# Cross-attention in eight batches: queries and keys regrouped by permuted head pairs, new prologue, another order inside a batch

## The chip, the core and the metric

The kernel runs on one core of one Trainium2 chip. The metric is device time in microseconds (us): the median of three runs for the kernel before. One more execution was profiled; all rows shown come from it.

## The reference

Image-prompted cross-attention: one set of queries, two sets of keys (112 text tokens, 8 image tokens with a mask from boxes), two softmaxes, one output projection and a residual. B, S, D = 8, 256, 320; 20 heads of 16 dimensions; context of 120 tokens of 512 values.

```python
text, ip_h = encoder_hidden_states[:, :end_pos], encoder_hidden_states[:, end_pos:]   # 112 and 8 tokens
q = _split_heads(hidden_states @ w_q, HEADS)
k = _split_heads(text @ w_k, HEADS);    v = _split_heads(text @ w_v, HEADS)
out_text = _merge_heads(_sdpa(q, k, v))
mask_ip = _ip_mask(bbox, B, S, hidden_states.dtype)          # 0 or -10000, from the boxes
k_ip = _split_heads(ip_h @ w_k_ip, HEADS);  v_ip = _split_heads(ip_h @ w_v_ip, HEADS)
out_ip = _merge_heads(_sdpa(q, k_ip, v_ip, mask=mask_ip))
out = (out_text + IP_SCALE * out_ip) @ w_out + b_out + hidden_states
```

## The kernel before, in words

All products run in fp32r on numbers split into a high and a low half (ACT casts the high half, DVE or POOL subtracts for the low one), so each product is two or three matmuls (helper `three`, L380). The engines' programs are written out by hand and synchronised with counting semaphores; nothing but the order in the code sets the order of the work.

The scores need the 16 dimensions of a head as contraction rows, stacked three times (high x high, high x low, low x high) to 96 rows. The projections yield queries and keys in another layout, so both go through DRAM (`q_dram`, `k_dram`): `store_queries` (L277) and `store_keys` (L324) write them, `queries` (L284) and `keys` (L268) read them back into `qs[k]` and `ks[k]`, two buffers used in turn. Keys are loaded in rows of 480 bytes by block, part (pairs 0 to 5, 6 to 9) and head of a pair; queries in rows of 1 KB. All these transfers are issued by SP, one after the other. The softmax shift (four rows below the 96) goes into `qs` by two transfers issued by ACT (`shifts`, L752).

Main loop, one step b for each batch, with c = b+1:
- `score_a(c, n)` (L449), n = 0 to 9: scores of the next batch with queries as rows, into two `a_bank`s. DVE reads each (`read_a`, L943 and L946): the maximum of the text keys and the image scores plus mask. They are called A0 to A9 in the text.
- `transpose_max(c)` turns the maxima; ACT and DVE split them (`high_shift`, `low_shift`) and they go to `qs` as the shift of batch c.
- `score_b(b, p)` (L475), p = 0 to 9 (B0 to B9): scores with keys as rows, shifted, into two `b_bank`s; ACT takes the exponential (`probabilities`, L764). The next but one needs the bank free.
- `text_out(b, part)` (L506): probabilities times values, in three parts; ACT copies them (`copy_text`), `queries_first` (L514) turns them, DVE normalises (`all_heads`, L982 and L984) into `on_q`.
- `transpose_ip(b)` (L489) turns the image probabilities; ACT and DVE split them into `pip` (`high_ip`, `low_ip`).
- `outputs(b-1)` (L533 and L380) turns `on_q` and adds the image part; ACT and DVE split it (`high_out`, `low_out`) into `on_h`, `on_l`; `project_out(b-1, t)` (L380) is the output projection, in two halves, into the `spare` banks; DVE adds the residual, SP stores.
- `project_q(b+3)` projects the queries three batches ahead, into the same `spare` banks.

Ahead of the loop the prologue loads and splits the weights and the context, projects all keys and values, stores the keys, and prepares queries and scores for the first batches. The order of a step on PE before is A0, A1, B0, B1, outputs, A2, transpose_ip, A3, B2, projection half 0, A4, B3, A5, B4, projection half 1 (b up to 4), and so on; transpose_ip waits for the `spare` banks, projection half 0 for `pip` out of them.

Of the kernel before, what the change touches and what calls it, by code (L numbers as in the profile page):

```python
# [84 lines left out]

def build(nc, xT, x, ctxT, ctx_ipT, bbox, wq, wk, wv, wk_ip, wv_ip, w_out, b_out, consts, out):
    ctx = ExitStack()
    with ctx:
# [3 lines left out]
        def sem(name):  # L92
# [6 lines left out]
        q_dram = nc.dram_tensor("q_dram", (2, 2, DP // 32, 32, S), F32, kind="Internal").ap()  # L99

# [10 lines left out]
        vt = sb("vt", [TEXT, B, VB])  # L111
# [14 lines left out]
        late = sb("late", [P, 4 * B * KEYS])  # L126
# [3 lines left out]
        kc_more = sb("kc_more", [P, 2, B * KEYS])  # L130
        kc = [late[:, n * B * KEYS:(n + 1) * B * KEYS] for n in range(4)] + [kc_more[:, n] for n in range(2)]
        kc = [t.bitcast(F32R).rearrange("p (b n) -> p b n", b=B) for t in kc]
        kc_h, kc_l = kc[0:XC], kc[XC:]
# [10 lines left out]
        qs = [sb("qs0", [P, PAIRS, S], F32R),  # L144
              key_w_flat[:, 2 * CC * DP:2 * CC * DP + PAIRS * S].rearrange("p (a n) -> p a n", a=PAIRS)]
        ks = [sb("ks0", [P, PAIRS, 2, KEYS], F32R),
              key_w_flat[:, 0:PAIRS * 2 * KEYS].rearrange("p (a s n) -> p a s n", a=PAIRS, s=2)]
# [37 lines left out]
        zeroed, ones_set, mask_ready, mask_step = (sem(n) for n in ("zeroed", "ones_set", "mask_ready", "mask_step"))  # L185
        k_ready, kh_done, kl_done, k_stored = (sem(n) for n in ("k_ready", "kh_done", "kl_done", "k_stored"))
# [19 lines left out]
        for j in range(CC):  # L206
            splits.append((wk_ctx_in[j], 32, wk_h[:, j, :], wk_l[:, j, :], w_raw[:, 0, j, :]))
            splits.append((wk_ctx_in[j], 32, ctx_h[:, j, :], ctx_l[:, j, :], ctx_raw[:, j, :]))
        splits.append((kip_in, 32, cip_h[:], cip_l[:], cip_raw[:]))
        splits.append((kip_in, 32, wkip_h[:], wkip_l[:], w_raw[:, 1]))  # L210
        K_SPLIT = len(splits)

        splits.append((wq_in, 16, wq_h[:], wq_l[:], w_raw[:, 0, 0:XC, :]))
        Q_SPLIT = len(splits)
        splits.append((wv_in, 16, wv_h[:], wv_l[:], w_raw[:, 1, :, 0:D]))
        V_SPLIT = len(splits)
        splits.append((vip_w_in, 16, wkip_h[:, :, 0:D], wkip_l[:, :, 0:D], ctx_raw[:, :, 0:D]))
        VIP_SPLIT = len(splits)
# [989 lines left out]
```

## Time and profile before

| | us |
|---|---|
| median of 3 runs | 234.65 (233.48 to 235.96) |
| the profiled execution, its time | 231.58 |
| the profiled execution, its span | 229.5 |

The span goes from the first to the last instruction. Busy times of PE (matmuls) and PEld (weight loads) overlap. The granted TensorE clock has two levels, 1.00 (2.4 GHz) and 0.50 (1.2 GHz); a figure between them is a mean over a stretch.

### The profile page before, as it was taken

How to read it: one execution, taken by the hardware profiler on the slowest of the kernel's cores; microseconds unless marked ns; L12 is line 12 of the kernel's file. 1: busy time of each engine (PE TensorE's matmuls, PEld its weight loads, DVE VectorE, ACT ScalarE, POOL GpSimd, SP SyncE). 2: the span in 40 equal slices, each digit the busy share in tenths (PEclk: the TensorE clock that was granted, in tenths of full speed). 3: DMA queues.
4: the chain of work that ended last, by engine and by line, in shares of the span. 5: the costliest groups of instructions: out<-in, count | busy, mean ns of one | idle time of the engine just before them, and what ended most of it. 6: DMA issues, size and time to landing. Idle time of an engine off the chain costs nothing.

```text
span 229.5 us, 4034 instructions
## 1 busy us (share of the span) xinstructions
PE 186.4 (81%) x1416; PEld 157.9 (69%) x1416; DVE 137.7 (60%) x318; ACT 108.9 (47%) x218; POOL 65.8 (29%) x65
## 2 busy tenths in 40 slices
PE   0699999893779928899699969968996996999794
PEld 0699999792766618768587766857776665767563
DVE  0779896454196133773865778387576658654342
ACT  3663672223175222475545547554553555355640
POOL 9012061001407040084037107402822026016120
PEclk9999999998597975899999999999998899799999
DMA  6999154969588669337907662693684176003011
GB/s 220 375 357 299 68 182 113 267 139 269 126 297 211 173 162 235 117 69 188 320 12 161 188 226 57 163 261 107 153 210 148 30 178 171 1 4 96 25 57 57
DMA packets 35267, 37.26 MB, mean 162 GB/s; under 512 B 11184, under 2 KB 32432, under 8 KB 35120
## 3 DMA queue, kind: packets, MB, share of 16 engines
q1 hardware_dynamic: 34896, 36.68, 55.9%
q10 hardware_dynamic: 352, 0.33, 0.5%
q8 instruction: 11, 0.18, 0.4%
q14 instruction: 8, 0.07, 0.1%
HBM read 25.22 MB, written 11.45 MB: 160 GB/s over the span
## 4 chain that ended last, share of the span: by engine, by line
PE 49%; DMA 15%; DVE 12%; SPq 11%; ACT 7%; issue 4%; ACTq 0%; DVEq 0%
PE spare L380 16%; PE t_banks L506 7%; DMA q_dram<-q_l 7%; SPq L268 5%; PE b_bank L475 5%; PE t_banks L380 4%; PE a_bank L449 4%; PE t_banks L514 3%; DVE pip L880 3%; DVE ctx_hl L880 3%; PE t_banks L533 3%; PE a_bank L380 3%; SPq L284 2%; PE b_bank L380 2%; DVE late L984 2%
## 5 line engine op out<-in xcount | busy, mean ns | idle before, releaser
L764 ACT ACTIVATE raw<-b_bank 112x512 f32<-112x512 f32 x76 | 43.4, 600 | 52.1 <-PE b_bank L475 51.6
L943 DVE TENSOR_REDUCE negmax<-a_bank 128x4 f32<-128x448 f32 x80 | 49.7, 621 | 21.6 <-PE a_bank L449 20.6
L1094 POOL TENSOR_TENSOR x_l<-x_raw,x_h 128x768 fp32r<-128x768 f32 x8 | 15.9, 1993 | 84.8 <-ACT x_h L713 84.8
L380 PE MATMUL spare<-wo_h,ctx_hl 128*128 128x320 f32 x80 | 21.7, 340 | 12.9 <-DVE pip L880 12.8
L380 PEld LDWEIGHTS spare<-wo_h,ctx_hl 128*128 128x128 f32 x80 | 14.6, 199 | 16.1 <-DVE pip L880 14.3
L506 PE MATMUL t_banks<-raw,vt 112*32 112x256 f32 x312 | 22.3, 397 | 1.2 <-ACT raw L764 1.2
L449 PE MATMUL a_bank<-ks,qs 96*128 96x240 f32 x80 | 16.8, 311 | 3.8 <-DMA qs<-q_dram 2.9
L380 PE MATMUL spare<-x_l,wq_h 128*128 128x256 f32 x72 | 19.9, 291 | 0.0
L449 PE MATMUL a_bank<-key_w 96*128 96x240 f32 x80 | 17.9, 315 | 2.0 <-DVE ips L946 1.2
L449 PEld LDWEIGHTS a_bank<-ks,qs 96*128 96x128 f32 x80 | 13.1, 208 | 6.6 <-DMA qs<-q_dram 3.5
L380 PE MATMUL spare<-x_h,wq_h 128*128 128x256 f32 x48 | 14.6, 305 | 3.6 <-POOL x_l L1094 3.6
L475 PE MATMUL b_bank<-qs,ks 100*112 100x256 f32 x80 | 16.7, 300 | 0.8 <-DMA qs<-shift 0.5
L449 PEld LDWEIGHTS a_bank<-key_w 96*128 96x128 f32 x80 | 13.0, 205 | 5.7 <-ACT raw L764 4.3
L784 ACT COPY late<-t_banks 128x512 f32<-128x512 f32 (+1 forms) x23 | 11.9, 519 | 10.1 <-DVE shift L880 6.8
L1137 POOL TENSOR_TENSOR xb<-late,bias 128x640 f32<-128x640 f32 x8 | 12.4, 1551 | 12.9 <-DMA late<-x 7.0
L962 DVE TENSOR_REDUCE ipz<-ipe 128x40 f32<-128x320 f32 x8 | 3.9, 486 | 20.2 <-ACT ipe L758 20.2
L380 PE MATMUL spare<-wo_l,ctx_hl 128*128 128x320 f32 x48 | 15.6, 325 | 0.0
L475 PE MATMUL b_bank<-key_w 100*112 100x256 f32 x72 | 14.5, 298 | 0.2 <-ACT raw L764 0.2
L380 PEld LDWEIGHTS spare<-x_l,wq_h 128*128 128x128 f32 x72 | 14.6, 202 | 0.0
L946 DVE TENSOR_TENSOR ips<-a_bank,mask 128x32 f32<-128x32 f32 x80 | 14.4, 180 | 0.0
L514 PE MATMUL t_banks<-con,late 128*128 128x128 f32 x70 | 11.2, 296 | 3.9 <-ACT late L784 3.8
L380 PE MATMUL spare<-x_h,wq_l 128*128 128x256 f32 x48 | 14.0, 292 | 0.0
(131 smaller groups left out, 414.9 us busy)
## 6 DMA issues: line engine op xcount, KB each, us to landing
x_raw<-xT SPq DMA_DIRECT2D x8, 384.0 KB, 4.7
q_dram<-q_h SPq DMA_DIRECT2D x8, 384.0 KB, 4.6
q_dram<-q_l SPq DMA_DIRECT2D x8, 384.0 KB, 5.0
late<-x SPq DMA_DIRECT2D x8, 320.0 KB, 4.8
qs<-q_dram SPq DMA_DIRECT2D x12, 192.0 KB, 3.4
key_w<-q_dram SPq DMA_DIRECT2D x12, 192.0 KB, 3.5
out<-late SPq DMA_DIRECT2D x7, 320.0 KB, 2.6
raw<-ctxT SPq DMA_DIRECT2D x4, 448.0 KB, 5.6
```

Of the source, the lines that this page charges most:

```text
L380: mm = pe.matmul(out_ap, lhsT, rhs, start=start and n == 0, stop=stop and n == len(products) - 1, **more)
L449: mm = pe.matmul(a_bank[n % 2][:, 2 * KEYS * p:2 * KEYS * (p + 1)], qs[k][0:STACK, 2 * g + p, t * P:(t + 1) * P], ks[k][0:STACK, 2 * g + p ...
L475: mm = pe.matmul(banks[p % len(banks)][0:TEXT, S * ab:S * ab + S], ks[k][0:STACK + SHIFT, p, ab, 0:TEXT], qs[k][0:STACK + SHIFT, p, :], st ...
L506: mm = pe.matmul(bk[32 * j:32 * j + 32, S * (g % 2):S * (g % 2) + S], vt[:, b, h * VW:h * VW + 32], probs[:, h // 2, S * (h % 2):S * (h % ...
L514: return pe.matmul(bk[:, at:at + P], tsb[:, g, t * P:(t + 1) * P], con[:, HEADS_FIRST:HEADS_FIRST + P], is_transpose=True, start=True, sto ...
L764: nc.scalar.activation(probs[:, p, :], b_banks(b)[p % len(b_banks(b))][0:TEXT, :], ACT.Exp, scale=SCALE).then_inc(p_done, 1)
L784: copy(tsb[:, 2 * part:2 * part + n, :], src[:, 0:S * n].rearrange("p (g n) -> p g n", g=n)).then_inc(t_copied, 1)
L880: sub = lambda o, a, b: nc.vector.tensor_tensor(o, a, b, ALU.subtract)
L943: nc.vector.tensor_reduce(negmax[:, t, :, 2 * g:2 * g + 2].rearrange("p a q -> p q a"), s[:, :, 0:TEXT].rearrange("p (q a) n -> p q a n", ...
L946: nc.vector.tensor_tensor(ips[:, t, heads, :], s[:, :, TEXT:KEYS], mask[:, t, c, :].unsqueeze(1).to_broadcast([P, GROUP, IP]), ALU.add).th ...
L1094: sub = lambda o, a, b: nc.gpsimd.tensor_tensor(o, a, b, ALU.subtract)
L1137: nc.gpsimd.tensor_tensor(xb[:], x_res[:], bias[:].unsqueeze(1).to_broadcast([P, QT, D]), ALU.add).then_inc(xb_done, 1)
```

## The change

Everything is computed as before. What differs:
- **Layout.** The host permutes the columns of wq, wk and wk_ip (`column_order`) so that partition (ab, d, j) of chunk m holds dimension d of one head of one pair. `q_dram` and `k_dram` hold the three stacked blocks in order, so that one transfer reads a part of the queries (96 rows) and two read a part of the keys (48 rows each). The stores write the high half of queries and of keys twice.
- **Issues.** The shift transfers go from ACT's queue to SP's, at the end of SP's step, behind the second part of keys and queries.
- **Step.** The outputs of batch b-1 come first, then A0, A1, B0, B1; A and B of the same number go together; `transpose_ip(b)` is at the end of step b, into the `b_bank`s; `project_q` is cut in two around `queries_first`. ACT and DVE follow; the outputs are released in two parts with all matmuls of chunks 0 and 1 first.
- **Prologue.** x and wq come earlier, wq and wv into `vt`'s room; query projection 0 stands between the key products; the keys of batch 0 and of batch 1 are stored as soon as half of the key chunks are done, the other six after the keys of batch 1 are loaded; the rows of ones are made once and copied by a transfer; the values' projection is spread around the scores of batch 0.

```diff
+def column_order():
+    order = []
+    for m in range(XC):
+        for ab in range(2):
+            for d in range(DH):
+                for j in range(4):
+                    if j < 2:
+                        order.append(DH * (2 * (XC * j + m) + ab) + d)
+                    elif m < 2:
+                        order.append(DH * (2 * (2 * XC + 2 * (j - 2) + m) + ab) + d)
+                    else:
+                        order.append(D)
+    return order
...
-        k_dram = nc.dram_tensor("k_dram", (2, PAIRS, 2, DH, B, KEYS), F32, kind="Internal").ap()
+        k_dram = nc.dram_tensor("k_dram", (B, 2, 3, DH, 4, XC, KEYS), F32, kind="Internal").ap()
+        q_dram = nc.dram_tensor("q_dram", (2, 2, 3, DH, 4, XC, S), F32, kind="Internal").ap()
...
+            def keys(c, k, part):
                 for ab in range(2):
-                    r = 32 * blk + DH * ab
-                    sp.dma_start(ks[k][r:r + DH, pairs, ab, :].bitcast(F32),
-                                 k_dram[blk % 2, pairs, ab, :, c, :].rearrange("p d n -> d p n")).then_inc(ks_in[part], 16)
+                    rows = slice(3 * DH * ab, 3 * DH * (ab + 1))
+                    sp.dma_start(pairs_of(ks[k][rows, ab], part),
+                                 rows_of(k_dram[c, ab].rearrange("b d j m n -> (b d) j m n"), part)
+                                 ).then_inc(ks_in[part], 16)
...
-                for part, (done, tile) in enumerate(((qh_done, q_h), (ql_done, q_l))):
+                for done, tile, blocks in ((qh_done, q_h, slice(0, 3, 2)), (ql_done, q_l, slice(1, 2))):
                     sp.wait_ge(done, 2 * (c + 1))
-                    sp.dma_start(q_dram[k, part].rearrange("(m j) r n -> (j r) m n", m=XC),
-                                 tile[:].bitcast(F32)).then_inc(q_stored, 16)
+                    for ab in range(2):
+                        src = tile[64 * ab:64 * ab + 64].rearrange("p m n -> p (m n)").bitcast(F32)
+                        dst = q_dram[k, ab, blocks].rearrange("b d j m n -> (d j) b (m n)")
+                        sp.dma_start(dst, src.unsqueeze(1).to_broadcast(list(dst.shape))).then_inc(q_stored, 16)
...
+            def queries(c, k, part):
+                sp.wait_ge(q_stored, 16 * 4 * (c + 1))
+                sp.dma_start(pairs_of(qs[k][0:STACK], part),
+                             rows_of(q_dram[k].rearrange("a b d j m n -> (a b d) j m n"), part)).then_inc(qs_in[part], 16)
...
+            def step(b, k):
+                if exists(b + 2):
+                    store_queries(b + 2, k)
+                if exists(b + 4):
+                    load_x(b + 4)
+                if b == 0:
+                    sp.wait_ge(va_ready, B)
+                    sp.wait_ge(vipn_stored, 16)
+                    load_vr(slice(0, 1), vr_first_in)
+                    load_vr(slice(1, B), vr_in)
+                residual(b)
+                if exists(b + 2):
+                    sp.wait_ge(b_ready, PAIRS * b + EARLY)
+                    keys(b + 2, k, 0)
+                    queries(b + 2, k, 0)
+                if exists(b - 1):
+                    store(b - 1)
+                if exists(b + 2):
+                    sp.wait_ge(b_ready, PAIRS * (b + 1))
+                    keys(b + 2, k, 1)
+                    queries(b + 2, k, 1)
+                if exists(b + 1):
+                    shifts(b + 1, 1 - k)
...
+            store_queries(0, 0)
+            load_x(2)
+            for part in range(2):
+                queries(0, 0, part)
+            sp.wait_ge(kh_done, 4)
+            sp.wait_ge(kl_done, 4)
+            store_keys(slice(0, 1), k_stored[0])
+            store_keys(slice(1, 2), k_stored[1])
...
+                keys(0, 0, part)
+            sp.wait_ge(zeroed, 5)
+            sp.wait_ge(marked, 2)
+            sp.dma_start(ks[1][STACK:STACK + SHIFT].rearrange("r s a n -> r (s a n)").bitcast(F32),
+                         ks[0][STACK:STACK + SHIFT].rearrange("r s a n -> r (s a n)").bitcast(F32)).then_inc(marks_in, 16)
+            store_queries(1, 1)
+            load_x(3)
...
+                keys(1, 1, part)
+            sp.wait_ge(kh_done, 7)
+            sp.wait_ge(kl_done, 7)
+            store_keys(slice(2, B), k_stored[2])
+            sp.wait_ge(vipn_done, 1)
+            for part in range(2):
+                sp.wait_ge(qs_in[part], 16)
+                queries(1, 1, part)
+            sp.dma_start(vip_dram.rearrange("k b n -> (k b) n"), vipn[:]).then_inc(vipn_stored, 16)
+            shifts(0, 0)
...
+                if exists(b - 1):
+                    outputs(b - 1)
                 score_a(c, 1 - k, 0)
                 score_a(c, 1 - k, 1)
...
                 score_b(b, k, 0)
                 score_b(b, k, 1)
-                if exists(b - 1):
-                    outputs(b - 1)
-                score_a(c, 1 - k, 2)
-                transpose_ip(b)
-                both(2, 3)
-                if exists(b - 1):
-                    pe.wait_ge(pil_done, 2 * (b + 1))
-                    project_out(b - 1, 0)
...
+                both(2)
+                both(3)
+                out_half(0)
+                both(4)
+                both(5)
                 text_out(b, 0)
-                both(6, 7)
-                both(7, 8)
-                both(8, 9)
...
+                both(6)
+                out_half(1)
+                both(7)
+                both(8)
+                both(9)
+                text_out(b, 1)
                 transpose_max(c)
+                text_out(b, 2)
+                pe.wait_ge(p_done, PAIRS * (b + 1))
+                transpose_ip(b, b_bank)
...
+                    project_q(b + 3, [0])
                 queries_first(b)
+                if exists(b + 3):
+                    project_q(b + 3, [1, 2])
```

## Rows read from the trace of the kernel before

**Rows 1.** The page: span, and busy time of each engine.

```profile
span 229.5 us, 4034 instructions
PE 186.4 (81%) x1416; PEld 157.9 (69%) x1416; DVE 137.7 (60%) x318; ACT 108.9 (47%) x218; POOL 65.8 (29%) x65
```

**Rows 2.** Stretches by batch: length; busy PE, PEld, DVE, ACT, POOL; clock, DMA share, GB/s.

```profile
63.52:87.05 23.53, 16.30 (x124) 12.04 (x123) 12.04 (x31) 10.58 (x22) 7.11 (x7) 0.85 0.78 209
87.05:108.60 21.55, 20.18 (x151) 17.14 (x152) 12.52 (x32) 11.01 (x23) 6.92 (x7) 0.85 0.58 152
...
128.83:149.05 20.22, 17.12 (x152) 14.16 (x152) 13.66 (x34) 10.91 (x23) 7.12 (x8) 1.00 0.57 161
...
169.30:189.40 20.10, 16.81 (x131) 13.23 (x130) 13.34 (x34) 9.18 (x19) 4.04 (x7) 0.92 0.50 135
189.40:208.60 19.20, 16.11 (x126) 12.83 (x126) 12.50 (x33) 9.29 (x19) 5.09 (x6) 0.91 0.19 52
208.60:229.50 20.90, 15.53 (x131) 12.15 (x129) 8.12 (x19) 9.46 (x20) 5.56 (x6) 1.00 0.19 64
```

**Rows 3.** The chain that ended last: start, length, what.

```profile
69.66 12.37 DMA q_dram<-q_l
...
185.96 4.00 DMA qs<-shift
```

**Rows 4.** PE timeline of the steady batch from 128.7 to 148.9 us.

```profile
128.67 0.69 PE L449 MATMUL a_bank<-ks,qs 96*128 96x240 f32 x4
...
130.37 0.85 PE L533 MATMUL t_banks<-con,late 128*128 128x128 f32 x6 [0.54 <-DVE late L984]
...
131.99 0.82 PE L489 MATMUL spare<-con,ipp 128*64 128x128 f32 x6
132.57 0.47 PE L449 MATMUL a_bank<-ks,qs 96*128 96x240 f32 x2
...
135.34 0.41 PE L380 MATMUL spare<-wo_h,ctx_hl 128*128 128x320 f32 x1 [2.07 <-DVE pip L880]
...
136.62 0.39 PE L449 MATMUL a_bank<-ks,qs 96*128 96x240 f32 x2
...
137.07 0.39 PE L449 MATMUL a_bank<-ks,qs 96*128 96x240 f32 x2
...
139.27 1.07 PE L506 MATMUL t_banks<-raw,vt 112*32 112x256 f32 x16
140.27 0.49 PE L449 MATMUL a_bank<-ks,qs 96*128 96x240 f32 x2
...
143.99 0.38 PE L459 MATMUL a_bank<-con,negmax 128*20 128x128 f32 x2
...
147.03 0.64 PE L506 MATMUL t_banks<-raw,vt 112*32 112x256 f32 x8
147.60 1.53 PE L514 MATMUL t_banks<-con,late 128*128 128x128 f32 x10
148.89 0.70 PE L449 MATMUL a_bank<-key_w 96*128 96x240 f32 x4
```

**Rows 5.** Groups by line and form in that batch: count, busy us, mean ns.

```profile
L943 DVE TENSOR_REDUCE negmax<-a_bank 128x4 f32<-128x448 f32 x10 | 6.2, 621 | 1.9 <-PE a_bank L449 1.8
L764 ACT ACTIVATE raw<-b_bank 112x512 f32<-112x512 f32 x10 | 5.7, 600 | 6.9 <-PE b_bank L475 6.8
```

**Rows 6.** PE timeline of the prologue.

```profile
36.24 0.46 PE L380 MATMUL spare<-key_w,cip_h 128*128 128x320 f32 x2
...
39.76 0.28 PE L380 MATMUL spare<-x_h,wq_h 128*128 128x256 f32 x1
...
43.86 0.72 PE L449 MATMUL a_bank<-ks,qs 96*128 96x240 f32 x4 [1.11 <-DMA qs<-q_dram]
...
58.70 0.55 PE L380 MATMUL spare<-x_h,wq_h 128*128 128x256 f32 x1 [3.60 <-POOL x_l L1094]
```

**Rows 7.** DVE timeline of the prologue, the rows of ones.

```profile
33.64 3.01 DVE L1071 CAST ks<-con 4x1200 fp32r<-4x1200 f32 x2
```

More of the change, by code:

```diff
@@ L287, in store, with shifts @@
+            def shifts(c, k):
+                for r, done, rows in ((STACK, sh_done, shift_h), (STACK + 2, sl_done, shift_l)):
+                    sp.wait_ge(done, c + 1)
+                    sp.dma_start(qs[k][r:r + 2, :, :].bitcast(F32), rows.bitcast(F32)).then_inc(shift_in, 16)
             def store(b):
@@ L679, in _ @@
                 project_v(b)
-            pe.wait_ge(ql_done, 2)
-            image_values()
-            project_v(3)
-            pe.wait_ge(vipn_done, 1)
-            project_q(1)
-            for n in range(2 * GROUPS):
-                score_a(0, 0, n)
-                if n % 2 and n < 8:
-                    project_v(4 + n // 2)
+            fill = [lambda: project_v(3), image_values, lambda: project_v(4), lambda: project_v(5), lambda: project_v(6)]
+            for g in range(GROUPS):
+                score_a(0, 0, 2 * g)
+                score_a(0, 0, 2 * g + 1)
+                if g == 1:
+                    pe.wait_ge(ql_done, 4)
+                fill[g]()
             pe.wait_ge(con_in, 16)
             transpose_max(0)
-            pe.wait_ge(ql_done, 4)
+            pe.wait_ge(vipn_done, 1)
             project_q(2)
-            pe.wait_ge(va_done, B)
-            pe.wait_ge(low, len(splits))
-            pe.wait_ge(ones_set, 4)
+            project_v(7)
             every_step(pe, step)
@@ L874, in _ @@
             high_q(2, 1)
+            copy_v(B - 1)
+            split_x(3)
             every_step(act, step)
@@ L885, in split @@
                 sub(lo, raw, hi).then_inc(low, 1)
-            for n in range(K_SPLIT):
-                split(n)
-            dve.wait_ge(con_in, 16)
-            dve.wait_ge(box_in, 16)
             steps = 0
@@ L925, in _ @@
-            split(VIP_SPLIT - 1)
-            dve.wait_ge(mask_ready, QT)
+                    for m in range(XC):
+                        dve.wait_ge(kh_done, XC * half + m + 2)
+                        sub(kc_l[:, b4, m, 0:TEXT], bank[2 * m + half][:, 0:448].rearrange("p (b n) -> p b n", b=4),
+                            kc_h[:, b4, m, 0:TEXT]).then_inc(kl_done, 1)
             def low_q(c, part):
@@ L1019, in step @@
                     low_out(b - 1)
-                read_a(c, 2)
-                low_ip(b)
-                read_a(c, 3)
-                read_a(c, 4)
+                for n in range(2, 5):
+                    read_a(c, n)
                 if exists(b - 1):
@@ L1026, in step @@
                 read_a(c, 5)
-                if exists(b - 1) and exists(b + 3):
+                read_a(c, 6)
+                if exists(b - 1):
                     add_residual(b - 1, 1)
-                for n in range(6, 2 * GROUPS):
+                for n in range(7, 2 * GROUPS):
                     read_a(c, n)
@@ L1143, in step @@
                 image_values(b)
-                if exists(b + 3):
-                    residual(b)
+                residual(b)
                 if exists(b + 1):
```

488 lines of the change are left out of this document (220 added, 268 removed).

## The prediction

> **What bounds the kernel now.** I read the page first, for the span and the busy shares: PE works in 81% of the span [rows 1]. That alone doesn't say that PE is the bound, so the next view is the table of stretches, one for each batch [rows 2]. The reader is to see three parts in it. Everything ahead of 63.5 us is the prologue. Then batch 0 takes 23.5 us and batch 1 21.6 us, at granted clocks of 0.85. Then comes a steady state of 20.2 us with PE busy for 17.1 of it, DVE for 13.7 and ACT for 10.9, the DMA engines at 0.57. Batches 5 and 6, which project no more queries, still take 20.1 and 19.2 us, and the last one 20.9. So PE leads, but it waits for about 3 us in each steady batch, and no other engine is full.
>
> The chain of waits tells why the start is slow: one store of q_l takes 12.37 us to land [rows 3], from 69.7 to 82.0, and the query loads of batch 2 can be issued only then; batch 1 begins at 87.05. The PE timeline of one steady batch [rows 4] shows where the 3 us go: PE waits for `on_q` ahead of the outputs (idle 0.54 us by the row), and 2.07 us for the low half of `pip` ahead of the output projection. These two stand in every steady batch.
>
> **The steady batch, worked out.** I take the length of each PE block from the starts of rows [rows 4]: a pair of score_a and score_b 137.07-136.62 = 0.45, ten of them 4.5; outputs, from 130.37 to 131.99 less the half pair 0.23 between them, 1.39; output projection 136.62-135.34 = 1.28, two halves 2.5; text_out 140.27-139.27 = 1.00 twice and 147.60-147.03 = 0.57; transpose_max 0.38; transpose_ip 132.57-131.99 = 0.58; project_q from 144.37 (143.99+0.38) to 147.03 = 2.66; queries_first to the next batch 148.89-147.60 = 1.29. Together 15.87 us. The batch takes 20.2, so 4.35 us are gaps: ahead of the outputs 0.8 (130.37-128.67 less two pairs), ahead of the projection 2.3 (135.34-132.57 less a pair), and the rest, 1.25, lies between pairs, where PE waits for an exponential (600 ns each) or a DVE read (621 ns for the maximum) [rows 5].
>
> After the change the order is: outputs, A0 A1, B0 B1, pairs 2 and 3, projection half 0, pairs 4 and 5, text 0, pair 6, projection half 1, pairs 7 to 9, text 1, transpose_max, text 2, transpose_ip, a third of project_q, queries_first, two thirds of project_q.
> - The 2.3 us go: transpose_ip moves to the end of the batch before, so `pip` is made under project_q and queries_first, and the projection needs only on_l. On DVE on_l stands behind read_a 0 and 1: A0 ends 1.39+0.23 = 1.6 us into the batch, two reads of some 0.7 each and the subtraction make it ready near 3.7, by my estimate, and PE gets there near 3.9 (1.39, four pairs, the stalls of the third point). No wait, but also only 0.2 us of cover.
> - The 0.8 us ahead of the outputs: from the end of queries_first (128.67, where A0 starts) to the start of the outputs (130.37) DVE and its latencies take 1.70 us [rows 4]. Now two thirds of project_q lie there, 2/3 of 2.66 = 1.77. Just covered, in batches that project queries.
> - The outputs ahead of the score products are not free: exponential 0 can start only when B0 is there, 1.39+0.45+0.23 = 2.1 us into the batch, and ACT is slow to come to it (split_x, high_out first). B2 waits for it, B3 for the next: about 0.4 + 0.5, taken as 0.95 us (bounds: 0, if the exponentials catch up; 1.4, the whole of the outputs' time).
> - The 1.25 us between pairs stay. DVE has 13.7 us of work, below the result.
>
> Sum: 15.87 + 1.25 + 0.95 = 18.1 us against 20.2 for batches 1 to 4. For batches 5 and 6 project_q is gone (-2.66) and with it the cover: the next outputs are PE's next instruction, so all 1.70 us are idle, where A0, A1, B0, B1 could have been done: 17.1 us each. The last batch: its 20.9 us lose the wait ahead of its outputs (1.3, now counted in the batch before) and gain 0.7 since its first exponentials come behind outputs and transpose_ip: 20.3.
>
> **The transfers.** Queries and keys go to DRAM in runs of 3 KB and 1.4 KB and come back in runs of 2 to 6 KB. Of SP's issues, twelve key loads and six query loads per batch become four and two, but the two query stores become four, and q_h is written twice. Bytes in a steady batch: q stores 1.18 MB (0.79 before), query loads 0.98, keys 0.46, x 0.39, residual 0.33, out 0.33, shift 0.04: 3.71 MB, before 3.32 (161 GB/s over 20.2 us is 3.26 [rows 2], so the count is right). The row's 161 GB/s at a share of 0.57 is 282 GB/s at full share; 3.71 MB then take 13.2 us of 18.1. Hidden. That the longer runs move faster is likely, but not counted.
>
> The shift rows move from ACT's queue to SP's, behind the second part of keys and queries (0.58 MB, 2 us at that rate). They are issued near 13 us into a batch, and B0 needs them at 18.1+1.39+0.45 = 19.9. In the one place where they were on the chain they took 4.00 us [rows 3], so they land near 17. Covered by 3 us; without that cover each further us costs one per batch. The Trainium skill, page "DMA: Bandwidth & Descriptors", section "Queues, rings and completion order", says that SP and ACT own separate rings on the same 16 engines, served in turn, while within one ring descriptors are consumed in order. This speaks against the move; by it alone the landing would be near 17 for a ring drained at 282 GB/s, and the sum stays; how it could decide otherwise is rival 1.
>
> **The prologue.** PE's work ahead of the first score product ended at 43.86-1.11 = 42.75 [rows 6]. image_values and project_v(3) (39.76-36.24 = 3.5 us) now stand behind it, so 39.2. The keys of batch 0 now wait only for half of the key chunks, with four stores and four loads to issue in place of six and twelve, so I take PE's 39.2; bounds 39.2 to 43.9 (no gain). A fill is half of those 3.5 us, 1.76, and with its two score products 2.2: five of them make 50.2, transpose_max 0.4, project_q(2) 2.7, project_v(7) 1.8: 55.1. The wait of 3.60 us for x_l ahead of project_q(2) [rows 6] is gone, since x is loaded and split earlier.
>
> Batch 0 needs queries(1), which queue behind 38 KB of marks, 1.15 MB of q stores, 0.39 of x, 0.46 of keys, and 3.3 MB of key stores (the high halves go out twice), plus themselves 0.59: 5.9 MB. They start when the marks are issued, about 37 us by my estimate: project_q(1) ends three project_v (5.3 us) ahead of 39.2, the halves of q take some, and the marks 3.01 us on DVE [rows 7]. At 282 GB/s: 58; at 300 to 340: 57 to 54. I take 56, and the shift of batch 0 behind it at 58.5. From there ten pairs at an exponential each and a text copy (6.3 us) give 65, then text 1, transpose_max, text 2, transpose_ip, project_q and queries_first, 6.5 us: 71.5. PE idles about 3 us ahead of it, and the granted clock was 0.85 over batches 0 and 1 [rows 2], which hold such waits; I add 2 us. Batch 1 begins at 73.5 instead of 87.05. Bounds: 70 (DMA at 340 GB/s, no slow clock) to 80.
>
> **The sum.** 73.5 + 4 x 18.1 + 2 x 17.1 + 20.3 = 200.4 us of span. The profiled execution has 229.5 in a time of 231.58 (2.1 around the span), and the median of the runs shown, 234.65, is 3.1 above it. 200.4 + 2.1 + 3.1 = 205.6 us.
>
> **The rivals.**
> 1. *The queue of SP becomes the wait.* Shift and queries land late each batch since all goes through one ring; for it speaks the 12.37 us landing, against it the 3 us of slack. If the shift lands 4 us later than I have it, batches 1 to 6 pay 1 us each and the prologue 3 more: 205.6 + 6 + 3 = 215. This is what the page's rule on rings, named above, would do here if the ring were backed up.
> 2. *The pairs hold the batch, not the two waits.* Outputs first delays the exponentials, ACT and DVE have the same 10.9 and 13.7 us of work, and the freed 3 us turn into waits between pairs. Steady batches of 19.5, others 18.5: 73.5+78+37+20.8 = 209.3 of span, 214.5 us.
> 3. *The other side: DMA becomes the bound.* Six batches of 3.71 MB and the 5.9 MB of the prologue at a rate r: 37 + 5.9/r, then 6 x 3.71/r, then 37 us for the last two batches. It equals the span of before at r = 183 GB/s; at 165 it gives a span of 245, 250 us. For it speaks that the batches moved only 135 to 161 GB/s; against it that the share was then 0.50 to 0.57 [rows 2].
> 4. *No loss from the outputs' place and a short prologue* (batches of 17.2, batch 1 at 71): 71+68.8+33+20 = 193, 198 us.
>
> **Chances and range.** Forecast 0.55, rivals 1 and 2 together 0.27, rival 3 0.03, rival 4 0.12, and 0.03 that the change moves nothing that counts. Range 197 to 217: it takes in rivals 4, 1 and 2. A measurement of this kernel can tell about 1% from no change. Faster by over 1%: 0.95; within 1%: 0.02; slower: 0.03.
>
> **What would show it.** In the profile after: no idle time for `pip` ahead of the output projection; outputs start without a wait after project_q but about 1.7 us after queries_first in the batches without one; batch lengths of 18.1 and 17.1; first score product near 39, batch 1 near 74; a q store landing in 5 us rather than 12; B0 never waiting for the shift but in batch 0. Wrong it would be if B0 waits for qs<-shift in every batch (rival 1), if the gaps between pairs grow beyond 2.3 us (rival 2), or if the DMA share is above 0.9 in steady batches (rival 3).

## The result, and the profile after

The change takes 220.56 us (median of 4 runs, 218.32 to 221.22) where the kernel before took 234.06 beside it (232.58 to 235.96): ratio 0.940, 95% interval 0.930 to 0.950. It is faster, as forecast, but 15.0 us slower than the predicted 205.6 and outside the range of 197 to 217. The profiled execution took 218.32 us, with a span of 216.0 (229.5 before [rows 1]).

The page of the kernel after: span and busy times, granted clock and DMA share by 40 slices, DMA packets.

```profile
span 216.0 us, 3964 instructions
PE 181.8 (84%) x1416; PEld 154.1 (71%) x1416; DVE 134.8 (62%) x316; ACT 111.2 (51%) x218; POOL 65.4 (30%) x65
...
PEclk9999999999955558969999999999999999999999
...
DMA packets 21226, 42.39 MB, mean 196 GB/s; under 512 B 2260, under 2 KB 12628, under 8 KB 21076
```

The clock row is low from 59 to 81 us, and once more from 92 to 97. Stretches of the kernel after, with the columns of [rows 2]: first the time in which batch 1's queries are on their way, then batch 0's step (from its first score product), and the steps of batches 1, 2, 3, 5, 6 and 7 (from the first instruction of the outputs):

```profile
39.07:65.40 26.33, 16.08 (x118) 15.76 (x118) 11.20 (x35) 5.50 (x13) 3.29 (x3) 0.87 0.93 264
...
65.41:86.80 21.39, 20.18 (x123) 14.95 (x123) 10.28 (x26) 8.54 (x16) 3.08 (x4) 0.60 0.87 195
86.80:108.58 21.78, 18.69 (x153) 15.76 (x151) 13.97 (x35) 12.34 (x25) 8.71 (x9) 0.92 0.69 191
108.58:126.26 17.68, 16.83 (x152) 14.19 (x151) 13.48 (x34) 11.39 (x23) 7.16 (x7) 1.00 0.82 211
126.26:143.95 17.69, 16.84 (x153) 14.20 (x152) 13.48 (x34) 11.39 (x23) 7.17 (x7) 1.00 0.77 213
161.62:178.45 16.83, 14.20 (x129) 11.34 (x127) 13.24 (x34) 9.89 (x20) 5.36 (x6) 1.00 0.78 211
178.45:195.29 16.84, 14.21 (x127) 11.36 (x127) 12.61 (x33) 9.52 (x19) 5.37 (x6) 1.00 0.15 47
195.29:216.00 20.71, 16.38 (x132) 12.55 (x132) 7.68 (x19) 9.44 (x20) 4.62 (x5) 0.99 0.10 34
```

A steady batch takes 17.68 us, where it took 20.22 [rows 2]; PE is idle for 0.85 us of it. All of the miss lies ahead of 108.6 us. The PE timeline shows where PE waited. A row gives start, length, engine, line and operation; the bracket gives PE's idle time ahead of the row and what ended it. In the kernel after, L500 is `score_a`, L527 `score_b` and L581 the outputs (in the experiments these numbers shift by a few lines):

```profile
40.33 0.68 PE L500 MATMUL a_bank<-ks,qs 96*128 96x240 f32 x4 [1.38 <-DMA ks<-k_dram]
...
65.41 1.21 PE L500 MATMUL a_bank<-key_w 96*128 96x240 f32 x4 [9.00 <-DMA key_w<-q_dram]
67.56 1.16 PE L527 MATMUL b_bank<-qs,ks 100*112 100x256 f32 x4 [0.94 <-DMA qs<-shift]
...
88.77 0.72 PE L500 MATMUL a_bank<-ks,qs 96*128 96x240 f32 x4 [0.43 <-DMA qs<-q_dram]
91.30 0.73 PE L527 MATMUL b_bank<-key_w 100*112 100x256 f32 x4 [1.82 <-DMA key_w<-shift]
...
110.40 0.64 PE L527 MATMUL b_bank<-qs,ks 100*112 100x256 f32 x4
...
178.45 0.63 PE L581 MATMUL t_banks<-con,late 128*128 128x128 f32 x4 [1.80 <-DVE late L1024]
```

(`qs[1]` and `ks[1]` lie in key_w's room.) Four waits matter: 9.00 us for batch 1's queries and 0.94 for the shift in batch 0's step, 0.43 and 1.82 for batch 2's queries and the next shift. SP's timeline (start, time spent issuing) shows how batch 1's queries come last in a row of issues that get longer:

```profile
39.07 0.76 SPq L403 DMA_DIRECT2D key_w<-ks  x1
39.88 1.34 SPq L322 DMA_DIRECT2D q_dram<-q_h  x2
41.27 3.03 SPq L322 DMA_DIRECT2D q_dram<-q_l  x2
...
45.04 2.44 SPq L309 DMA_DIRECT2D key_w<-k_dram  x4
47.58 9.40 SPq L336 DMA_DIRECT2D k_dram<-late  x6
57.09 3.25 SPq L326 DMA_DIRECT2D key_w<-q_dram  x2
```

The six key stores take 9.40 us to issue, the two query loads 3.25. Two readings fit: SP's issuing is the limit, or the issues are long because the DMA engines are full (share 0.93, row 39.07). And batch 1 needs more than its own queries: the chain of waits has a shift of 8.99 us in it.

```profile
82.26 8.99 DMA key_w<-shift
```

### The profile page after: what moved, and what is told of

Same layout as the page of the kernel before. It is cut to its first block, busy times and chain, and to the rows that moved or that the text cites. A ratio compares the mean times of both kernels' runs of the same rounds, so it can differ in the third digit from the quotient of the medians.

```text
span 216.0 us, 3964 instructions
## 1 busy us (share of the span) xinstructions
PE 181.8 (84%) x1416; PEld 154.1 (71%) x1416; DVE 134.8 (62%) x316; ACT 111.2 (51%) x218; POOL 65.4 (30%) x65
## 2 busy tenths in 40 slices
DMA packets 21226, 42.39 MB, mean 196 GB/s; under 512 B 2260, under 2 KB 12628, under 8 KB 21076
## 4 chain that ended last, share of the span: by engine, by line
PE 60%; SPq 14%; DMA 8%; DVE 8%; ACT 5%; issue 3%; DVEq 0%
PE spare L432 18%; PE t_banks L554 10%; PE a_bank L500 9%; PE b_bank L527 7%; SPq L336 6%; DMA key_w<-shift 4%; PE t_banks L432 4%; DMA qs<-shift 2%; PE t_banks L581 2%; PE a_bank L432 2%; PE t_banks L562 2%; SPq L322 2%; PE b_bank L537 2%; ACT raw L802 2%; PE b_bank L432 2%
## 5 line engine op out<-in xcount | busy, mean ns | idle before, releaser
L500 PE MATMUL a_bank<-key_w 96*128 96x240 f32 x80 | 19.1, 334 | 11.8 <-DMA key_w<-q_dram 9.0
L500 PEld LDWEIGHTS a_bank<-key_w 96*128 96x128 f32 x80 | 13.9, 220 | 16.4 <-DMA key_w<-q_dram 9.3
L554 PE MATMUL t_banks<-raw,vt 112*32 112x256 f32 x312 | 23.8, 418 | 0.0
L432 PE MATMUL spare<-wo_h,ctx_hl 128*128 128x320 f32 x80 | 20.4, 323 | 1.1 <-DVE pip L924 1.0
L500 PE MATMUL a_bank<-ks,qs 96*128 96x240 f32 x80 | 15.9, 297 | 4.3 <-DMA ks<-k_dram 1.4
L527 PE MATMUL b_bank<-qs,ks 100*112 100x256 f32 x80 | 17.7, 316 | 0.9 <-DMA qs<-shift 0.9
L500 PEld LDWEIGHTS a_bank<-ks,qs 96*128 96x128 f32 x80 | 12.0, 193 | 7.6 <-ACT raw L802 5.0
L527 PE MATMUL b_bank<-key_w 100*112 100x256 f32 x72 | 14.4, 294 | 1.8 <-DMA key_w<-shift 1.8
L1166 POOL TENSOR_TENSOR ipp<-ipe,ipr 128x320 f32<-128x320 f32 x8 | 6.0, 746 | 30.6 <-DVE ipr L1005 30.6
L527 PEld LDWEIGHTS b_bank<-qs,ks 100*112 100x112 f32 x80 | 13.4, 208 | 1.2 <-issue 1.2
L554 PEld LDWEIGHTS t_banks<-raw,vt 112*32 112x32 f32 x312 | 8.2, 115 | 7.6 <-issue 3.4
L432 PEld LDWEIGHTS spare<-x_l,wq_h 128*128 128x128 f32 x72 | 13.6, 188 | 0.0
```

The source lines that it names most:

```text
L432: mm = pe.matmul(out_ap, lhsT, rhs, start=start and n == 0, stop=stop and n == len(products) - 1, **more)
L500: mm = pe.matmul(a_bank[n % 2][:, 2 * KEYS * p:2 * KEYS * (p + 1)].rearrange("p (s n) -> p s n", s=2), qs[k][0:STACK, 2 * g + p, t * P:(t ...
L527: mm = pe.matmul(banks[p % len(banks)][0:TEXT, S * ab:S * ab + S], ks[k][0:STACK + SHIFT, ab, p, 0:TEXT], qs[k][0:STACK + SHIFT, p, :], st ...
L554: mm = pe.matmul(bk[32 * j:32 * j + 32, S * (g % 2):S * (g % 2) + S], vt[:, b, h * VW:h * VW + 32], probs[:, h // 2, S * (h % 2):S * (h % ...
L1166: nc.gpsimd.tensor_tensor(ipp[:, :, 0:H, :], ipe[:], ipr[:].unsqueeze(3).to_broadcast([P, QT, H, IP]), ALU.mult).then_inc(ipp_done, 1)
```

## The experiments

Each is an edit of the changed kernel. The kernel before ran beside each of them on the same chip, so the ratios are compared; those of the change are 0.940 [0.930, 0.950]. The kernel before is itself uneven: the runs of it that enter the ratio average 234.2 us beside the change and 229.1 to 233.4 us beside the experiments. The change's ratio may thus be some 0.01 too low, and the times in us are to be read along with the ratios.

**Queries ahead of the key stores.** e1 moves one call:

```diff
-            sp.wait_ge(kh_done, 7)
-            sp.wait_ge(kl_done, 7)
-            store_keys(slice(2, B), k_stored[2])
             sp.wait_ge(vipn_done, 1)
...
+            sp.wait_ge(kh_done, 7)
+            sp.wait_ge(kl_done, 7)
+            store_keys(slice(2, B), k_stored[2])
             shifts(0, 0)
```

> The change with one edit on SP in the prologue: the query loads of batch 1 and the small image-value store are issued ahead of the key stores of batches 2 to 7 (3.3 MB). Theory 1 (these stores, ahead of the query loads in one ring, hold batch 0): the first score product of batch 1's queries comes at 55 to 57 us instead of 65.4; but the shift of batch 0 is still issued behind the stores, so B0 stays near 67 and the time moves by no more than 1 us (219 to 221). Theory 2 (the wait is for the query stores or a latency, not for what stands ahead): the first product stays at 65.

221.54 us (the change: 220.56), ratio 0.960 [0.953, 0.966]: no gain. The PE timeline of e1, batch 0's step and the start of batch 1's:

```profile
58.52 0.61 PE L500 MATMUL a_bank<-key_w 96*128 96x240 f32 x4
...
65.64 1.17 PE L527 MATMUL b_bank<-qs,ks 100*112 100x256 f32 x4 [6.51 <-DMA qs<-shift]
...
90.58 1.21 PE L500 MATMUL a_bank<-ks,qs 96*128 96x240 f32 x4 [4.44 <-DMA qs<-q_dram]
```

The first product comes 6.9 us earlier, without a wait; then B0 waits 6.51 us for the shift, now behind the key stores, and so does all that SP has to issue next. Batch 1 begins at 84.61 us, 2.2 us earlier than in the change, and then takes 27.3 us instead of 21.8. In this run the order in the ring decided who waits and brought no time back.

**The shift by ACT.** e3 gives the shift transfers back to ACT's queue, e2 does so on top of e1.

> The change with the shift rows issued by ACT again, nothing else. Rival 1 of the prediction (the ring of SP delays the shift): the waits of B0 (0.9 us in batch 0, 1.8 in batch 1) go, and with them the time falls by 2 to 4 us. If the shift is only a part of it, B0 of batch 0 still stands behind A0 at 65.4 and only batch 1's 1.8 us go: 1 to 2 us. ACT pays 1.2 us of issuing a batch, behind which the copies for pip wait: at most 0.3 us a batch.

> As the run before it, and the shift rows are issued by ACT, in its own ring, in every batch. Theory 1: both waits of batch 0 go; B0 near 57 to 58 instead of 67.6, and if nothing else holds batch 1, the time falls by 9 to 10 us to 211. Theory 2 (the total of bytes up to batch 2's queries sets the start of batch 1, wherever the stores stand): batch 0 starts early but batch 1's A0 waits for its queries until 84 or later; the time falls by 2 to 5 us only.

e3: 221.59 us, 0.958 [0.949, 0.967], like the change. e2: 225.32, 0.975 [0.964, 0.985], slower. In e2 ACT issues the shift at 56.2 us, and B0 still waits:

```profile
65.30 1.17 PE L519 MATMUL b_bank<-qs,ks 100*112 100x256 f32 x4 [4.61 <-DMA qs<-shift]
...
95.71 1.21 PE L492 MATMUL a_bank<-ks,qs 96*128 96x240 f32 x4 [10.58 <-DMA qs<-q_dram]
```

Here a queue of its own didn't bring the shift past the transfers that the sixteen engines had in hand. That e2 came out slower was expected by neither of the two theories: batch 2's query stores are issued at 69.07 us (64.74 in e1), and their loads are waited for until 95.71; why SP comes to these stores later was not traced. The rival "SP's queue is the wait" falls in the steady batches (e3) and in the prologue (e2).

**The outputs behind the score products.** e5 moves the outputs behind A0, A1, B0, B1, to see what the turned order costs.

```diff
-                if exists(b - 1):
-                    outputs(b - 1)
...
+                if exists(b - 1):
+                    outputs(b - 1)
                 both(2)
```

> The change with the outputs of the batch before issued behind A0, A1, B0, B1, as before the change, all else kept. Expected from the prediction's terms: the gap of 0.95 us behind B1 closes in batches 1 to 4 and the 1.7 us ahead of the outputs in batches 6 and 7 close by 0.9: together 5 to 6 us, 215. Rival: DVE and ACT take the queue of reads and copies in another order only, the gaps move to the output projection, which waits for on_l: within 1.5 us of the change.

227.55 us, 0.976 [0.963, 0.988]: slower. A steady batch takes 18.01 us (first score product 112.28 to the next one 130.29) instead of 17.68. The wait between pairs stands now behind the outputs, and is larger, 0.97 us for an exponential, where the change has 0.47. The expected gain of 5 to 6 us did not come:

```profile
115.71 0.49 PE L500 MATMUL a_bank<-key_w 96*128 96x240 f32 x2 [0.97 <-ACT raw L802]
```

The prediction charged the outputs' place with 0.95 us a batch; the other place costs 0.3 us more. That is 1.3 us over four batches. The rest was not traced to a cause. The profiled execution was the longest of the four (231.18 us; the shortest took 224.49), and its last two batches took 22.96 and 25.25 us, where the change has 16.84 and 20.71.

**Issues or bytes.** Three runs tell these apart. e7 writes the high half of the keys once and reads it twice (1.1 MB less in the stores of batches 2 to 7, four key loads for a part instead of two). e10 has the six key stores issued by ACT between its copies: same bytes, six issues less on SP. e12 leaves issues and order alone (still six stores) and takes the bytes: the keys of batches 3 to 7 are not stored, and these batches load batch 2's, so that their scores are not the reference's. Two of its edits, and the one that keeps the stores at six:

```diff
-                                 rows_of(k_dram[c, ab].rearrange("b d j m n -> (b d) j m n"), part)
+                                 rows_of(k_dram[min(c, 2), ab].rearrange("b d j m n -> (b d) j m n"), part)
...
-                one = batches.stop - batches.start == 1
+                one = batches.start < 2
...
-            store_keys(slice(2, B), k_stored[2])
+            store_keys(slice(2, 3), k_stored[2])
```

> The change with the high halves of the keys written to DRAM once and read twice: 1.1 MB fewer key stores ahead of batch 1's query loads (2.2 instead of 3.3 MB), four key loads per part instead of two. Theory 1/2 (volume in the ring at 264 GB/s): the first score product of batch 1's queries at 61 instead of 65.4, B0 at 63, and the time falls by 4 us (216 to 217). Rival (the stores' bytes are not the limit, but the issue of long transfers on SP, 1.6 to 2.3 us each): four stores less of ten issues, but eight key loads more: no more than 1 us.

> Only the six stores of the keys of batches 2 to 7 move from SP's chain to ScalarE's (one each, between its copies of the values' products); same bytes. SP's chain loses 9.4 us between 47.6 and 57.1. Theory 'SP's own issue chain sets the prologue': the two loads of batch 1's queries are issued at about 48 and land by 56 to 58, the first score product of batch 1 starts there without the 9.0 us wait, batch 1's stage starts 4 to 9 us earlier, 212 to 217 us. Rival 'the bytes are in the way, whoever issues them': the DMA engines show a share of 1.0 from 40 to 62, the queries land no earlier than 61 or the shift no earlier than 65, batch 1 then waits for its next queries, and the time is 219 to 221, or more where ScalarE's issuing delays its copies.

> Leaves out the keys of batches 3 to 7: the six stores in the prologue write those of batch 2 alone (90 KB each instead of 540), and batches 3 to 7 load batch 2's keys, so that their scores are not the reference's. Issues, their order and SP's waits stay; 2.7 MB of stores are gone. Theory 'bytes in front of the queries, at the rate at which the DMA engines are full': 2.7 MB at the 264 GB/s of 39 to 65 us are 10.2 us, batch 1's queries land by 56, its first score product starts at about 56 without the 9.0 us wait, the issues themselves get shorter, batch 1's stage begins near 76, and the time is 207 to 212. Rival 'the issues themselves hold the chain': the six stores and two loads take their 12.6 us as before, and the first score product starts at 61 or later, the time stays at 217 to 221.

e7: 218.93 us, 0.942 [0.932, 0.953]. e10: 217.95, 0.932 [0.923, 0.942]. e12: 215.22, 0.920 [0.913, 0.927]. SP's timeline in e10, then the PE timeline:

```profile
39.61 4.90 SPq L322 DMA_DIRECT2D q_dram<-q_h  x2
44.55 4.24 SPq L322 DMA_DIRECT2D q_dram<-q_l  x2
...
50.35 8.03 SPq L309 DMA_DIRECT2D key_w<-k_dram  x4
58.48 0.93 SPq L326 DMA_DIRECT2D key_w<-q_dram  x2
```

```profile
65.11 1.21 PE L498 MATMUL a_bank<-key_w 96*128 96x240 f32 x4 [8.01 <-DMA key_w<-q_dram]
```

SP has six stores less and issues the queries at 58.5 all the same, 1.4 us later than the change: its other issues have grown from 1.34, 3.03 and 2.44 us to 4.90, 4.24 and 8.03. The engines' share from 36 to 66 us is 0.96 (0.92 in the change). So the long issues come with full engines, whoever issues. In e12 the same six stores take 4.04 us, and the wait is gone. SP's and PE's timelines in e12:

```profile
47.24 4.04 SPq L336 DMA_DIRECT2D k_dram<-late  x6
51.39 0.99 SPq L326 DMA_DIRECT2D key_w<-q_dram  x2
```

```profile
56.67 0.61 PE L500 MATMUL a_bank<-key_w 96*128 96x240 f32 x4
...
59.15 0.70 PE L527 MATMUL b_bank<-qs,ks 100*112 100x256 f32 x4 [1.87 <-DMA qs<-shift]
...
82.11 0.71 PE L500 MATMUL a_bank<-ks,qs 96*128 96x240 f32 x4 [3.39 <-DMA qs<-q_dram]
```

So the bytes hold the queries. The edit takes packets away with the bytes (21226 to 19306 in the whole kernel), and no run tells the two apart. That 56.7 and 59.2 us are almost the 56 and 58.5 of the prediction is no support for its sum: the prediction counted the 3.3 MB of key stores, of which e12 leaves out 2.8, and PE's own work ends near 56.4 anyway.

e7 is the case between, and its expectation from the bytes, a first product at 61, missed. The engines are less full, but the key loads of batches 0 and 1 take SP 3.79 and 3.67 us instead of 1.95 and 2.44, which uses up what the four stores save (5.87 us for 9.40). SP comes to the query loads at 57.12 as before, and the first product stays at 66.00. So the number of issues counts too, where the engines have room. SP's timeline and the stretch:

```profile
51.14 5.87 SPq L335 DMA_DIRECT2D k_dram<-late  x4
57.12 3.72 SPq L327 DMA_DIRECT2D key_w<-q_dram  x2
```

```profile
36.00:66.00 30.00, 19.73 (x144) 19.13 (x142) 14.72 (x41) 6.43 (x15) 4.79 (x4) 0.90 0.82 214
```

(The change has 0.92 and 259 GB/s there.) The Trainium skill, page "DMA: Bandwidth & Descriptors", section "Queues, rings and completion order", says that each DMA engine takes turns between the rings that have work for it. e10 agrees: with stores in a second ring the engines moved 267 GB/s from 39.07 us to the landing at 65.1, and 264 in the change. The second ring shared the engines' time and added next to none.

e12 gains 9 us on the first product but only some 5 on the time: the last PE row of e12 shows a longer wait for batch 2's queries. Batch 1 begins at 77.19 us, 9.6 us earlier than in the change, but takes 26.8 us instead of 21.8, with waits of 3.39 and 2.20 us and a clock of 0.50 behind them (86 to 90 us). That is the second question.

**What holds batch 1.** Ahead of batch 2's queries SP issues `load_vr`, the load of the image values, for batches 1 to 7: 1.15 MB in one piece. e6 puts it at the end of step 0, e8 is e6 and e7 together. e9 asks for the clock instead: 48 more matmuls on PE, whose results nobody reads, fill the wait ahead of batch 0's step. The edit of e6:

```diff
                     load_vr(slice(0, 1), vr_first_in)
-                    load_vr(slice(1, B), vr_in)
...
                     shifts(b + 1, 1 - k)
+                if b == 0:
+                    load_vr(slice(1, B), vr_in)
```

> The change with one transfer pair moved: the image values of batches 1 to 7 (1.15 MB, read from 80 KB of DRAM by a broadcast) are loaded at the end of SP's step 0 instead of ahead of the residual and the keys and queries of batch 2. Theory 2 (bytes ahead of batch 2's queries set the start of batch 1): A0 of batch 2's scores has no wait and the shift of batch 1 comes in time, the B0 wait of 1.8 us goes: 2 to 3 us less, 218 to 219. Rival (step 0 is held by PE at the low clock, 20.2 of its 21.4 us busy): the wait goes, but batch 1 only starts 0.4 us earlier: within 1 us of the change plus at most the 1.8.

> Both edits of the two runs before it. Volume theory: 5 to 7 us less than the change (214 to 216), batch 0 from 61, no wait at the start of batch 1.

> The change with 48 matmuls of 448 columns (9.8 us of PE work at full clock, nobody reads the result) in the gap ahead of batch 0. If the half clock of batch 0 costs what its rows say (18.0 us of PE blocks at half clock against 11 to 12 at full), batch 0 ends 4 to 6 us earlier, unless the transfers for batch 1 hold it; then A0 of batch 2's scores waits for its queries and the time falls by 1 to 3 us only. If the granted clock falls anyway, nothing changes (220.5).

e6: 218.34 us, 0.935 [0.922, 0.947]. e8: 218.46, 0.939 [0.927, 0.951]. e9: 220.36, 0.947 [0.935, 0.960]. None is clearly faster than the change. In e6 (profiled in an execution of 219.53 us, the longest of its four) batch 1 takes 17.7 us and has no wait for a transfer of a microsecond or more, but batch 2 has one, and runs at half clock behind it. The PE timeline and the chain of waits of e6:

```profile
109.58 1.20 PE L528 MATMUL b_bank<-qs,ks 100*112 100x256 f32 x4 [2.47 <-DMA qs<-shift]
```

```profile
90.86 9.35 DMA q_dram<-q_l
...
103.37 6.16 DMA qs<-shift
```

The piece now stands ahead of batch 3's query stores: one takes 9.35 us to land, SP waits for it before it issues the queries and the shift. In e8 that shift costs 3.49 us. In e9 the clock is at 1.00 up to some 70 us, then it falls too, and batch 1 waits (stretches and PE timeline of e9):

```profile
68.00:72.00 4.00, 3.11 (x18) 2.72 (x18) 2.19 (x7) 2.17 (x4) 0.00 (x0) 0.81 0.90 267
72.00:76.00 4.00, 4.00 (x26) 2.48 (x26) 1.60 (x6) 1.90 (x4) 1.92 (x3) 0.50 0.67 160
```

```profile
90.71 1.00 PE L500 MATMUL a_bank<-ks,qs 96*128 96x240 f32 x4 [3.16 <-DMA qs<-q_dram]
```

**Both causes together.** e14 is e12 with the late load; e16 loads the image values batch by batch, 160 KB at the end of each step; e18 is e12 and e16 together. From e6 to e16:

```diff
-                if b == 0:
-                    load_vr(slice(1, B), vr_in)
+                if exists(b + 1):
+                    if b:
+                        sp.wait_ge(vm_done, b)
+                    load_vr(slice(b + 1, b + 2), vr_in if (b + 1) % 2 else vr_first_in)
```

> Leaves out the keys of batches 3 to 7 (their scores are not the reference's), and puts the load of the image values of batches 1 to 7 at the end of SP's first step. Theory 'the second part of the miss is that load in front of batch 2's queries': with the queries of batch 1 on time (first score product near 57), the wait of 3.4 us for batch 2's queries and of 2.2 us for the shift fall, batch 1's stage starts near 77, and the time is 207 to 211. Rival 'the clock': batch 0's step stays at half clock, so batch 1's stage starts no earlier than 79 and the time is 212 to 215 even without a wait for a transfer.

> The image values of batches 1 to 7 are loaded batch by batch, 160 KB at the end of each of SP's steps, instead of 1.12 MB at once. Theory: where the load stands in one piece it holds what is queued behind it (batch 2's queries in the change; the query stores of batch 3, 10.5 us to landing, where it is put at the end of the first step). In small pieces neither wait is left: batch 1 and batch 2 take about 17.7 us each once batch 1 begins near 88, the first score product of batch 1's queries still waits till about 65, 213 to 216 us. Rival: each piece stands in front of the next step's query stores and shift and costs every batch some; steady batches over 18 us and 218 to 222.

> Leaves out the keys of batches 3 to 7 (their scores are not the reference's) and loads the image values batch by batch. If the two parts of the miss are the bytes of the key stores and the image values' load in one piece, and nothing else, the queries of batch 1 are there near 57, batch 1 starts near 77, batches 1 to 4 take 17.7 each, and the profiled span is 202 to 203, the time 203 to 206, which is the forecast of 205.6. If a third wait is behind them (the clock falling again in batch 1 or 2, or a shift that lands late), 207 to 210.

e14: 209.83 us, 0.905 [0.898, 0.912]; batch 2 waits 2.53 us for its shift, and a query store takes 10.54 us in the chain. e16: 214.99, 0.929 [0.921, 0.937]; the first product still waits 9.49 us, but batches 1 and 2 are steady batches:

```profile
66.00:88.48 22.48, 20.30 (x122) 15.02 (x123) 10.66 (x27) 9.60 (x18) 4.60 (x5) 0.59 0.58 169
88.48:106.16 17.68, 16.84 (x152) 14.21 (x151) 13.47 (x34) 11.39 (x23) 7.14 (x7) 1.00 0.81 218
106.16:123.84 17.68, 16.83 (x153) 14.21 (x152) 13.46 (x34) 11.39 (x23) 7.13 (x7) 1.00 0.85 216
```

e18: 203.42 us (200.13 to 205.44), 0.880 [0.865, 0.896], span of the profiled execution 201.4. Its PE timeline, the same points:

```profile
56.72 0.61 PE L503 MATMUL a_bank<-key_w 96*128 96x240 f32 x4
...
59.38 0.70 PE L530 MATMUL b_bank<-qs,ks 100*112 100x256 f32 x4 [2.05 <-DMA qs<-shift]
...
74.74 0.60 PE L584 MATMUL t_banks<-con,late 128*128 128x128 f32 x4
```

Batch 1 starts at 74.7 (forecast 73.5), the span is 201.4 (forecast 200.4; the spans of its four executions go from 198.0 to 203.1). With 2.8 MB out of the way and the load in pieces the kernel reaches what was predicted for the change, but with fewer bytes than the prediction itself had counted. And the span agrees in part by luck: 1.2 us more up to batch 1, 1.7 less for batches 1 to 4, 1.4 more for the last three.

**The best correct versions.** e11 has ACT's key stores and the late load; e15 is the same kernel in more rounds; e13 adds the keys written once; e17 has ACT's key stores and the load by batch.

> The stores of the keys of batches 2 to 7 by ScalarE, and the load of the image values of batches 1 to 7 put behind batch 2's queries, at the end of SP's first step. Theory 'SP's issue chain, then the load of the image values in front of batch 2's queries': both waits fall, batch 1's stage starts by 80 and batch 1 shows no wait for its queries; 210 to 214 us. Rival 'what is gained is met at the next batch's shift, because the first transfers still all have to be moved': as with the image values late alone, a wait of 2 us or more for the shift stands in batch 2 and the time is 217 to 220.

> The kernel with ScalarE's stores and late image values once more, in more rounds, since its first comparison gave no interval. If its gain over the change is real, 212 to 217 us with the first score product of batch 1's queries not waiting for them; if the 215.57 was chance, 217 to 221.

> The version of the parts that each helped: keys written once (1.1 MB less in the prologue), their stores for batches 2 to 7 issued by ScalarE, image values of batches 1 to 7 loaded at the end of SP's first step. Theory of the bytes: the prologue's transfers end 4 us earlier than those of the kernel with ScalarE's stores and late image values, the shift of batch 0 no longer waits over 1 us, and the time is 209 to 213. Rival 'issues': eight more key loads on SP's chain take back what ScalarE took off it, and the time is 214 to 218.

> The same, with the stores of the keys of batches 2 to 7 issued by ScalarE. Theory: the two add, as far as ScalarE's stores gained anything by themselves (0 to 3 us): 211 to 215 us. Rival: the first score product still waits for the bytes till 65, ScalarE's stores bring nothing, same as the run before within 1 us.

e11: 215.57 us, its comparison gave no interval; e15: 216.95, 0.925 [0.917, 0.934]; e13: 217.38, 0.929 [0.922, 0.935]; e17: 212.67 (210.61 to 216.80), 0.918 [0.908, 0.928], the best kernel that computes everything. Its interval lies below that of the change. In e17 the first product comes at 64.49 after a wait of 5.16 us, and batches 1 and 2 take 17.65 and 17.68 us. In e16, on the same chip, these are 67.02 and 9.49, and batch 1 begins at 88.48, in e17 at 85.28. So ACT's stores may be worth some 2 us, but the intervals of e16 and e17 overlap. e13 shows again no gain from the keys written once.

## Why the prediction was right or wrong

Its direction was right, its size wrong, by 15.6 us of span (216.0 against 200.4). The span, term by term: +13.3 since batch 1 starts at 86.80 and not at 73.5; +3.7 for batch 1 (21.78 against 18.1); -1.3 for batches 2 to 4 (three of 17.68 against 18.1); -0.5 for batches 5 and 6 (16.84 against 17.1); +0.4 for the last. The time missed by 15.0 us, 0.6 less, since 4.6 us lie around the span and between profiled run and median, where 5.2 were forecast.

- **The steady batch: right, by 0.4 us.** The wait for `pip` is gone from all steady batches. In batches 5 and 6 PE waits 1.80 us ahead of the outputs, forecast 1.70. One term in it was too large: the 0.95 us for the outputs' place. The change loses 0.47 us to the first exponentials, and in e5 the other place cost more.
- **Rivals 1 and 2: not so.** No steady B0 waits for the shift, ACT's queue for it changes nothing (e3), and in batches of 17.68 us the gaps between pairs are 0.85 us, not over 2.3. Rival 3 neither: 211 GB/s in a steady batch; but its DMA share is 0.82, not far from full. Rival 4 had the batch (17.2) as far below the measured 17.68 as the forecast (18.1) was above, and the prologue wrong.
- **The first score product: nearly.** 40.33 against 39.2. PE's work ended at 38.95, but the keys of batch 0, taken to be there, were waited for, 1.38 us. The fills end at 56.4 (65.41 less the wait of 9.00) against 55.1.
- **The failed step: "5.9 MB ... at 300 to 340: 57 to 54. I take 56".** The queries were there at 65.4. Three parts, with the 0.31 MB per us that 56 stands for. The marks are issued at 39.07, not 37: 2.1 us. From there to 65.40 264 GB/s moved 6.95 MB, not 5.9: the sum had one part of the query loads (0.59 MB) where both are on their way, and left out the image values' store, the keys of batch 0 still in flight and the first of batch 2's query stores; 1.05/0.31 = 3.4 us. And the rate: 6.95/0.264 less 6.95/0.31 = 3.9 us. Together 9.4. The rate was there to be read: the text worked out 282 GB/s at full share, 264 at a share of 0.93 is 284, and then it took 310 for no row. e12 shows that the bytes were the wait: 2.8 MB less, and the products stand at 56.7 and 59.2.
- **The second failed step: "From there ... 6.5 us: 71.5 ... I add 2 us."** From B0 at 67.56 to batch 1 the change takes 19.2 us, where 15 were forecast. The step runs at a granted clock of 0.50 up to 82 us. In e14, with a wait of only 1.59 us ahead of B0, it is 17.6, at a clock of 0.69, 0.50 and 0.53 up to 72 us; in e18, with the clock at 0.78 to 1.00, it is 15.4. In steady batch 2 the same blocks take 13.5 us at a clock of 1.00 (from B0 at 110.40 to 126.26, less two projection halves of 1.2 each), near the forecast's 13 without its 2 us. So the term for the clock was mis-sized: by these rows it is 5.7 us in the change and 1.9 in e18. Together with the queries this puts batch 1 outside the prediction's bounds of 70 to 80.
- **What no step named: batch 1's own waits.** The prediction gave batch 1 a steady 18.1 us, and it took 21.78, with waits of 0.43 and 1.82 us and a clock of 0.66 from 92 to 97 us. The load of the image values stood in the diff, 1.15 MB in one piece ahead of batch 2's queries, and wasn't counted. Moved as one piece it holds the next batch (e6, e14); in pieces it holds none (e16: 17.68 and 17.68).
- **The whole.** With the key bytes and the load in one piece taken away the span is 201.4 (e18).

## What to carry to other kernels

Count what is in flight, not only what is queued, when a transfer must land behind others; divide by the rate at full share that a row shows, and take no better one. Then follow each large transfer to what is queued behind it: moved as a whole it only changes whom it holds, cut into one piece for each step it held nobody in the batches that follow (e16). A change of order among full DMA engines, alone or with the shift on another queue, moved the wait and did not bring the end forward (e1, e2). Fewer bytes did, by some 5 us alone (e12), and by 17 with the load in pieces (e18).

## What was not expected of the hardware

- The time to issue a DMA is not fixed. The same two stores of q_h took 1.34 us on SP in the change and 4.90 in e10, where ACT issued others at the same time; the six key stores 9.40 us with 540 KB each and 4.04 with 90 KB (e12).
- Longer contiguous runs did not move faster here. In a steady batch before, 161 GB/s at a share of 0.57 are 282 at full share [rows 2]; after, in longer runs and with more stores among them, 211 at 0.82 are 257. The prologue has 284.
- The clock fell without an idle wait of length: in e14 PE waited 1.59 us ahead of B0, was busy 3.55 of the next 4 us at 0.69, and then ran at 0.50 though busy all the time. Filling the wait ahead of it (e9) put off the fall, from about 59 to about 70 us, and gained nothing.

```profile
60.00:64.00 4.00, 3.55 (x19) 2.92 (x17) 2.27 (x7) 2.88 (x5) 0.82 (x1) 0.69 0.89 256
64.00:68.00 4.00, 4.00 (x26) 2.44 (x25) 1.60 (x5) 1.78 (x3) 1.14 (x2) 0.50 0.94 228
```

(Stretches of e14.) Why stays open: e18 waits longer ahead of B0 (2.05 us), and its clock is 0.78, 0.79 and then 1.00 in the same stretches.
